# Four graph-attention layers on 16 graphs a core: last pair's graphs as separate steps, layer norm split between VectorE and GpSimd, new orders

### What does this kernel compute?

```python
def L0(x, adj):                       # L3 has the same form with its own weights
    fp = x @ fc_w.T + fc_b
    logits = (fp @ q_w + q_b) + (fp @ k_w + k_b).T
    masked = logits + (1.0 - adj) * -1e9
    masked = where(masked >= 0, masked, 0.01 * masked)
    return softmax(masked) @ fp + x

def L1(x, adj):
    scores = (x @ Wq + bq) @ (x @ Wk + bk).T / 16
    scores = where(adj == 0, -1e18, scores)
    attn = where(adj == 0, 0.0, softmax(scores))
    y = x + (attn @ x) @ Wc
    return (y - mean(y)) * rsqrt(var(y) + 1e-5) * gamma + beta

def L2(x, adj):                       # 8 heads of 32
    Q, K, V = x @ W_q + b_q, x @ W_k + b_k, x @ W_v + b_v
    scores = Q_h @ K_h.T / sqrt(32)
    scores += (x @ w_g[:256])[:, None] + (x @ w_g[256:])[None, :] + b_g + log(adj + 1e-9)
    return concat_h(softmax(scores) @ V_h) + x
```

### What was edited?

- From the minima of layer 2 on, pair 7 is done as two steps of one graph each, numbered 7 and 8 in the orders (`halves`, `span`, `whole`). All earlier steps of pair 7 and all steps of the other pairs keep both graphs.
- Layer 1's mask gets the row term added on GpSimd (`mask_and_row1`), and VectorE adds the scores and takes the minimum of the negated sum in one custom operation for each graph, in place of an addition and a reduction.
- The layer norm is `(y - mean) * rstd` on VectorE, then `* gamma` and `+ beta` as two GpSimd operations on both graphs; before, it was two VectorE operations for each graph. Layer 2's residual sum moves from VectorE to GpSimd.
- The rows gamma, beta, b_v and b_fc are loaded from DRAM by broadcast; before, TensorE spread them over the partitions and ScalarE copied them out. The constants' products take 2 matmuls in place of 12, layer 1's bias products 4 in place of 8 (a bias becomes a column of the combined weight).
- `o2` has two buffers for one; all five orders and the table of banks are new.

```diff
 SYNC_ORDER = """
-adj:2 xt:3 xt:4 x:2 ...
+adj:0 table:0 w0:0 adj:1 xt:1 xt:2 wk1:0 w2q:0 x:0 x:1 adj:2 wq1:0 xt:3 w1c:0 xt:4 adj:3 x:2 rows2:0 w2k:0 xt:5
+rows1:0 w3:0 x:3 w2v:0 xt:6 ...
...
 TENSOR_ORDER (its end)
-kb3:4 kt2:7 pt2_3:6 cb2:7 pt2_2:6 pt2_1:6 pt2_0:6 sc:7 pt3:4 xt3:5 pv3:4 pv2:6 p3:5 kb3:5 pt2_2:7 pt2_0:7 ot2:6
-pt2_3:7 pt2_1:7 xt3:6 pt3:5 pv2:7 pv3:5 ot2:7 p3:6 xt3:7 kb3:6 p3:7 kb3:7 pt3:6 pv3:6 pt3:7 pv3:7
+cb2:7 pt2_0:6 pt2_1:6 pt2_3:6 ot2:5 pt2_2:6 sc:7 pt3:4 xt3:5 pv2:6 pt2_2:7 pv3:4 p3:5 kb3:5 ot2:6 pt2_0:7 pt2_3:7
+pt2_1:7 pv2:7 pt2_2:8 pt2_0:8 pt3:5 xt3:6 pt2_1:8 ot2:7 pt2_3:8 pv3:5 pv2:8 p3:6 ot2:8 xt3:7 kb3:6 xt3:8 p3:7 p3:8
+pt3:6 kb3:7 kb3:8 pv3:6 pt3:7 pt3:8 pv3:7 pv3:8
...
+        def whole(pair):
+            return min(pair, LAST)
+        def halves(n, pair):
+            return range(G) if n < 3 or pair < LAST else (pair - LAST,)
+        def span(n, pair):
+            return slice(halves(n, pair)[0], halves(n, pair)[-1] + 1)
...
-            def masked_scores1(pair):
+            def scores_and_minima1(pair):
                 ready(dve, made["s1"], pair)
-                ready(dve, s["row1"], pair)
-                ready(dve, s["neg1"], pair)
+                ready(dve, s["mask1"], pair)
...
                 for g in range(G):
-                    last = dve.scalar_tensor_tensor(out=at(lk[1], pair)[:, g, :], in0=bank_of("s1", pair)[:, g * P:(g + 1) * P],
-                                                    scalar=at(row1, pair)[:, g:g + 1], in1=at(neg1, pair)[:, g, :],
-                                                    op0=ALU.add, op1=ALU.add)
+                    last = dve.tensor_tensor_reduce(
+                        at(lk[1], pair)[:, g, :], bank_of("s1", pair)[:, g * P:(g + 1) * P], at(neg1, pair)[:, g, :],
+                        -1.0, HUGE, ALU.add, ALU.min, at(nmax[1], pair)[:, g:g + 1])
                 last.then_inc(drained["s1"], 1)
...
-                dve.tensor_reduce(at(nmax[1], pair), at(lk[1], pair), AX_X, ALU.max, negate=True).then_inc(s["max1"], 1)
...
-            def scaled_deviation1(pair):
...
-            def layer_norm1(pair):
...
+            def normal_rows1(pair):
+                ready(dve, s["rstd1"], pair)
+                read_out(dve, s["scaled1"], pair, "gam1")
                 for g in range(G):
+                    last = dve.tensor_scalar(at(gam1, pair)[:, g, :], at(sum1, pair)[:, g, :], at(mean1, pair)[:, g, 0:1],
+                                             at(rstd1, pair)[:, g:g + 1], ALU.subtract, ALU.mult)
+                last.then_inc(s["normal1"], 1)
...
+            def mask_and_row1(pair):
+                ready(pool, s["row1"], pair)
+                ready(pool, s["neg1"], pair)
+                for g in range(G):
+                    last = pool.tensor_scalar(at(neg1, pair)[:, g, :], at(neg1, pair)[:, g, :], at(row1, pair)[:, g:g + 1], 1.0,
+                                              ALU.add, ALU.mult)
+                last.then_inc(s["mask1"], 1)
+            def scaled_rows1(pair):
...
+                ready(pool, s["normal1"], pair)
+                read_out(pool, s["x2_ready"], pair, "gam1")
+                pool.tensor_tensor(at(scaled1, pair), at(gam1, pair), row_of(GAMMA), ALU.mult).then_inc(s["scaled1"], 1)
+            def layer_norm1(pair):
+                ready(pool, s["scaled1"], pair)
...
+                pool.tensor_tensor(at(x2, pair), at(scaled1, pair), row_of(BETA), ALU.add).then_inc(s["x2_ready"], 1)
+            def residual_sum2(pair):
+                ready(pool, drained["ot2"], pair)
+                ready(pool, s["x2_ready"], whole(pair))
...
+                gs = span(3, pair)
+                pool.tensor_tensor(at(x3, pair)[:, gs], at(o2, pair)[:, gs], at(x2, pair)[:, gs], ALU.add)\
+                   .then_inc(s["x3_ready"], 1)
...
+            def load_rows(part, first, end):
+                return lambda pair: sp.dma_start(
+                    flat(rows[:, first:end]), ins["later_rows"][:, (first - GAMMA) * D:(end - GAMMA) * D].broadcast_to([P, (end - first) * D]))\
+                    .then_inc(s[f"rows{part}_loaded"], 16)
```

More of the change, by code:

```diff
@@ L33 @@
 FC_B0, GAMMA, BETA, BV2, B_FC3 = range(len(ROWS))
[L34 to L37, removed]
+LATER_ROWS = ROWS[GAMMA:]
+COLUMNS = ("L0_gnn_fc_b", "L3_gnn_b_fc", "L0_gnn_q_w", "L0_gnn_k_w", "L3_gnn_w_q", "L3_gnn_w_k",
+           "L1_gnn_bq", "L1_gnn_bk", "L2_gnn_b_q", "L2_gnn_b_k", "L2_gnn_w_g_rows", "L2_gnn_w_g_columns")
+B0, B3, Q_W0, K_W0, W_Q3, W_K3, BQ1, BK1, BQ2, BK2, GATE2, _ = range(len(COLUMNS))
+LEFT_RIGHT = ((B0, Q_W0, 2), (B3, W_Q3, 2), (BQ1, BK1, 1))
+N_CONST = sum(n for _, _, n in LEFT_RIGHT)
 SCALARS = ("L0_gnn_q_b", "L0_gnn_k_b", "L3_gnn_b_q", "L3_gnn_b_k", "L2_gnn_b_g")
@@ L98 @@
+ot2c:8 hi3:7 hi3:8 exp3:6 pt3c:6 exp3:7 exp3:8 pt3c:7 pt3c:8
 """
 VECTOR_ORDER = """
[L101 to L104, removed]
@@ L189, in steps, with sequence, banks_in @@
     return [(name, int(pair)) for name, pair in (word.split(":") for word in order.split())]
+def sequence(order, names):
+    return {step: n + 1 for n, step in enumerate(x for x in steps(order) if x[0] in names)}
+def banks_in(name, pair):
+    return 1 if name == "p3" and pair >= LAST else PRODUCTS[name]
 def bank_users():
@@ L195, in bank_users @@
         for name in BEGINS.get(step, (step,)):
-            for bank in range(BANKS[name][pair], BANKS[name][pair] + PRODUCTS[name]):
+            for bank in range(BANKS[name][pair], BANKS[name][pair] + banks_in(name, pair)):
                 if bank in holder:
@@ L205, in build_program @@
     used_before = bank_users()
+    hi_steps = sequence(SCALAR_ORDER, ("w0hi", "mhi", "chi", *(f"whi{i}" for i in range(len(LATER_WEIGHTS)))))
+    lo_steps = sequence(GPSIMD_ORDER, [f"wlo{i}" for i in range(len(LATER_WEIGHTS))])
+    setup_steps = sequence(VECTOR_ORDER, ("ones", "prods", "bkcol", "w0lo", "clo", "consts2"))
     with ExitStack() as ctx:
@@ L235, in build_program @@
         gate_const2 = sb("gate_const2", [P, G, 2])
+        products = sb("products", [P, C, N_CONST])
         row_const1 = sb("row_const1", [P, 1])
@@ L366, in _ @@
             for i, stored in enumerate(y_stored):
-                sp.wait_ge(stored, 16 * len(range(i, pairs, len(y_stored))))
+                sp.wait_ge(stored, 16 * sum(whole(pair) % len(y_stored) == i for pair in range(pairs + 1)))
         @block.tensor
@@ L371, in warm_up @@
             def warm_up(pair):
-                pe.wait_ge(s["ones_done"], 1)
+                pe.wait_ge(s["vector_setup"], setup_steps["ones", 0])
                 for _ in range(WARM):
@@ L391, in constant_products @@
             def constant_products(pair):
-                pe.wait_ge(s["table_loaded"], 16)
+                pe.wait_ge(s["vector_setup"], setup_steps["ones", 0])
+                pe.wait_ge(s["vector_setup"], setup_steps["prods", 0])
                 take_bank(pe, "cst", pair)
-                for i, (left, right) in enumerate(((FC_B0, Q_W0), (B_FC3, W_Q3), (BQ1, BQ1))):
-                    for c in range(C):
-                        last = pe.matmul(bank_of("cst", pair)[:, 2 * i:2 * i + 2],
-                                         column[:, c, left:left + 1].broadcast_to([P, P]), column[:, c, right:right + 2],
-                                         start=(c == 0), stop=(c == C - 1))
+                for c in range(C):
+                    last = pe.matmul(bank_of("cst", pair)[:, 0:N_CONST], ones[:], products[:, c, :], start=(c == 0), stop=(c == C - 1))
                 last.then_inc(made["cst"], 1)
@@ L404, in bias_products1 @@
                 pe.wait_ge(s["table_loaded"], 16)
-                pe.wait_ge(s["wq1_loaded"], 16)
                 pe.wait_ge(s["wk1_loaded"], 16)
                 take_bank(pe, "cst1", pair)
-                for i, name in enumerate(("wq1_t", "wk1_t")):
-                    for m in range(C):
-                        for c in range(C):
-                            first = (i * C + m) * 2
-                            last = pe.matmul(bank_of("cst1", pair)[:, first:first + 2],
-                                             staged[name][:, c, m * P:(m + 1) * P], column[:, c, BQ1:BQ1 + 2],
-                                             start=(c == 0), stop=(c == C - 1))
+                for m in range(C):
+                    for c in range(C):
+                        last = pe.matmul(bank_of("cst1", pair)[:, 2 * m:2 * m + 2],
+                                         staged["wk1_t"][:, c, m * P:(m + 1) * P], column[:, c, BQ1:BQ1 + 2],
+                                         start=(c == 0), stop=(c == C - 1))
                 last.then_inc(made["cst1"], 1)
@@ L434, in first_projection0, with first_logits0, direct_products @@
                 moved(pe, xt_loaded, pair)
-                for first, end in parts:
-                    if end == DX and pair == 0:
-                        pe.wait_ge(drained["sp0"], 1)
-                    for g in range(G):
-                        if first == 0:
```

(94 more changed lines are left out.)

352 lines of the change are left out of this document (176 added, 176 removed), and 64 rows, old and new, of tables (BANKS, PRODUCTS, RINGS).

### Where does the old version spend its time?

The page is one execution under the profiler, slowest core; times in us unless marked ns, Lnnn a source line. Parts: engine busy times, 40 slices in busy tenths (PEclk is TensorE's granted clock), DMA queues, the critical chain, the costliest instruction groups (busy, mean ns, idle before and its releaser), DMA issues.

```text
span 200.0 us, 5647 instructions; the slowest of 8 cores (196.7 to 200.0 us)
## 1 busy us (share of the span) xinstructions
PE 187.0 (93%) x1770; PEld 171.3 (86%) x1770; DVE 163.7 (82%) x646; ACT 146.2 (73%) x521; POOL 43.5 (22%) x49
## 2 busy tenths in 40 slices
PE   7979999989999999999999999999999999968772
PEld 7968999989989898999989989999989989746541
DVE  0344967999999799996899999997997998884862
ACT  2124568814699899799889985598989999998140
POOL 0050549570814004302142131200330100000000
PEclk9988999999999999999999999999999999999997
DMA  6793166010000310106000100010000010010103
GB/s 140 220 280 111 28 184 160 9 48 0 3 2 3 92 44 2 30 20 162 5 3 5 51 5 28 0 57 0 5 0 0 5 54 3 3 52 0 56 3 105
DMA packets 10030, 9.89 MB, mean 49 GB/s; under 512 B 656, under 2 KB 8976, under 8 KB 10000
## 3 DMA queue, kind: packets, MB, share of 16 engines
q1 hardware_dynamic: 9856, 9.26, 16.5%
q10 hardware_dynamic: 144, 0.26, 0.5%
HBM read 7.42 MB, written 2.10 MB: 48 GB/s over the span
## 4 chain that ended last, share of the span: by engine, by line
PE 53%; DVE 4%; issue 1%; ACT 1%; DVEq 0%
PE ps L450 23%; PE ps L532 7%; PE ps L567 5%; PE ps L463 4%; PE ps L582 4%; PE ps L556 3%; PE ps L522 2%; PE ps L512 2%; PE ps L543 2%; PE ps L593 1%; DVE x L1083 1%; DVE o_sb L1073 1%; DVE leaky_sb L912 0%; DVE leaky_sb L923 0%; DVE xlo L860 0%
## 5 line engine op out<-in xcount | busy, mean ns | idle before, releaser
L744 ACT ACTIVATE te_sb<-te_sb,nmax 128x128 f32<-128x128 f32 x128 | 49.6, 395 | 1.1 <-DVE nmax L1043 1.0
L1043 DVE CUSTOM_DVE_ANT_0 te_sb<-ps,pair_bias_sb 128x128 f32<-128x128 f32 x128 | 28.7, 285 | 1.9 <-PE ps L556 1.4
L691 ACT ACTIVATE e_sb<-leaky_sb,nmax 128x128 f32<-128x128 f32 x48 | 18.9, 396 | 12.5 <-DVE nmax L928 11.5
L744 ACT ACTIVATION_READ_ACCUMULATOR te_sb<-te_sb,nmax 128x1 f32 x128 | 24.8, 194 | 0.0
L677 ACT ACTIVATE xhi<-ps 128x512 fp32r<-128x512 f32 x24 | 14.3, 594 | 10.8 <-PE ps L463 10.3
L860 DVE TENSOR_TENSOR xlo<-ps,xhi 128x512 fp32r<-128x512 f32 x24 | 16.5, 686 | 4.2 <-ACT xhi L677 4.1
L567 PE MATMUL ps<-table,te_sb 128*128 128x128 f32 x128 | 17.7, 274 | 1.2 <-DVE leaky_sb L912 1.2
L532 PE MATMUL ps<-fp_sb,pt_sb 128*128 128x256 f32 x64 | 16.9, 386 | 1.0 <-ACT pt_sb L701 0.9
L724 ACT ACTIVATE ptm_sb<-ps 128x512 f32<-128x512 f32 x32 | 17.6, 595 | 0.2
L1168 POOL TENSOR_TENSOR rstd_sb<-veps_sb,minus_half 128x2 f32<-128x2 f32 x8 | 6.2, 776 | 51.4 <-DVE veps_sb L1006 51.4
L567 PEld LDWEIGHTS ps<-table,te_sb 128*128 128x128 f32 x128 | 14.5, 141 | 2.2 <-issue 1.8
(11 more groups left out here) (129 smaller groups left out, 529.2 us busy)
## 6 DMA issues: line engine op xcount, KB each, us to landing
x<-in_x SPq DMA_DIRECT2D x8, 256.0 KB, 5.0
out<-y SPq DMA_DIRECT2D x8, 256.0 KB, 2.1
xt<-in_x_turned SPq DMA_DIRECT2D x7, 256.0 KB, 4.9
adj<-in_adj SPq DMA_DIRECT2D x8, 128.0 KB, 3.3
w_2v<-in_W_v_and_gate SPq DMA_DIRECT2D x1, 258.0 KB, 9.5
xt<-in_x_turned ACTq DMA_DIRECT2D x1, 256.0 KB, 3.9
w<-in_fc_w_t SPq DMA_DIRECT2D x1, 256.0 KB, 5.3
te_sb<-in_Wq_t SPq DMA_DIRECT2D x1, 256.0 KB, 7.7
```

What stands on the lines that cost most here:

```text
L691: last = act.activation(at(e[n], pair)[:, g, :], at(lk[n], pair)[:, g, :], ACT.Exp, bias=at(nmax[n], pair)[:, g:g + 1], accum_out=at(rsum[ ...
L744: last = act.activation(at(te2, pair)[:, j, c, g, :], at(te2, pair)[:, j, c, g, :], ACT.Exp, scale=-1.0, bias=at(nmax2, pair)[:, j, c, g:g ...
L1043: last = dve.tensor_tensor_reduce(at(te2, pair)[:, j, c, g, :], bank_of(f"sc{j}", pair)[:, (c * G + g) * P:(c * G + g + 1) * P], at(pair_b ...
```

### What were the times without the change?

| | before |
| --- | --- |
| time, median of 3 runs | 203.67 us (201.78 to 204.4) |
| time of the profiled execution | 201.76 us |
| span of its slowest core (core 6) | 200.0 us |
| spans of all cores | 196.7 to 200.0 us |
| TensorE busy | 187.0 us (93%) |
| VectorE busy | 163.7 us (82%) |
| ScalarE busy | 146.2 us (73%) |
| GpSimd busy | 43.5 us (22%) |
| moved by DMA | 9.89 MB |

### Faster or slower?

The edit saved 3.6% of the run time.

| | before | after |
| --- | --- | --- |
| time, median | 203.19 us (4 runs) | 194.64 us (4 runs, 194.28 to 195.06) |
| ratio to before | | 0.9637, interval 0.9602 to 0.9672 |
| profiled execution, time / span of its slowest core | 201.76 / 200.0 us | 195.06 / 193.3 us |
| spans of all cores | 196.7 to 200.0 us | 190.4 to 193.3 us |

The kernel became 3.6% faster. Medians are over all executions; the ratios leave out the few in which the cores of one die showed a lower clock throughout and took some per cent longer.

The account below looks back on a forecast made before the run. The prediction took TensorE to bound the kernel through its middle, with gains mostly at the two ends, where it waits on chains. It took 3.5 + 1.5 + 0.8 = 5.8 us off 203.67: 197.9 us, range 193.5 to 202.0 us.

Parts of the forecast that it names:

- The end: Serial chain after the last pair's normalised heads, 11.0 us: separate steps for the two graphs take 3.5 us off.
- The start: Ahead of the middle: eight of 18 spreading matmuls go, bias products shrink, broadcast loads give part back; 1.5 us off.
- The middle: VectorE gets cheaper passes, GpSimd gains three a pair; with TensorE nearly full this brings 0.8 us, the rest becomes slack.
- the forecast's bound of 1.2 us: From 40 to 80 us, VectorE work taken away is worth at most the 1.2 us in which TensorE idled.
- The way to the other side: GpSimd's 1.36 us passes ahead of layer 2 and 3's transposes stop TensorE 0.9 us in eight pairs, 7 us: 205 us.

Follow-up runs that it names:

- the one attempt: The kernel before with only its orders and banks moved, by a search on a model of the engines, no operation changed: 209.07 us, ratio 1.0348.

### Why was the prediction right, and where its terms were off?

Forecast were 197.9 us, in a range of 193.5 to 202.0 us; measured were 194.64 us against 203.19 us. The direction and the range held, the gain was 8.5 us for 5.8 us. The main cause of what was measured is the relief of VectorE together with orders that are built on it: VectorE's work fell from 163.7 to 146.7 us, and with mask, layer norm and residual sum put back on VectorE alone, the changed kernel took 203.29 us, where the kernel before took 202.05 us. How much of this is the relief and how much the orders isn't separated: in another pair of orders, in which the changed kernel itself took 202.72 us, the same work put back took 203.44 us, and the old operations weren't tried in orders that suit them better than their own (the one attempt took 209.07 us). Two other parts go with it. TensorE's preparation shrank: with its spreading and bias products repeated as often as before, and the constants' products twice as often as before, the changed kernel took 200.3 us. And the last pair was split: added alone to the kernel before, the split gave 200.09 us against 201.44 us. These prices are each taken in another kernel and don't sum.

Layer 2's scores of the first and of the last pair part the kernel into a start, a middle and an end. On a core at full clock the time fell by 6.3 us: 2.7 us in the start, 1.0 us in the middle and 2.6 us in the end, with the same work counted in each. Beside the 1.5, 0.8 and 3.5 us that were forecast, the sum of 5.8 us lies near it by luck in part, as a start priced too small and an end priced too large cancel.

**The end (forecast 3.5 us).** The argument was that the last pair's chain is serial and halves with the graphs. The mechanism was right: from the last transposes to the end of y the chain went from 9.6 to 6.9 us, and its last projection from 1.73 us for 12 matmuls to 0.99 us for 6. The term was too large. On a core at full clock, the stretch from the last scores to the end went from 28.4 to 25.8 us, 2.6 us, and only 1.4 us of it are the split's.

**The start (forecast 1.5 us).** It priced the matmuls that go: eight spreading matmuls, 1.6 us, and about half a microsecond for the bias products, less something for the loads. On a core at full clock about 1.9 us of TensorE's work went, and 0.75 us of waiting with it, 2.7 us; repeated, more of these matmuls than the kernel before had cost 1.3 and 1.6 us on the two cores at full clock. The step that failed is that the start was priced on matmuls alone. It left out the clock: with the repeats the granted clock of one core fell to 0.50 and 0.64 between 10 and 20 us, and its first scores came 5.6 us later than on a core at full clock. A run of the kernel before had 5.9 cores of 8 with a lowered mean clock, one of the changed kernel 0.5, and the time is that of the slowest core. The trace before shows it: its slowest core is at 0.84 and 0.81 in these ten microseconds, four of the eight cores at a mean of 0.986 or 0.987, and those four were the longest, 199.2 to 200.0 us. That the smaller preparation alone kept the clock up isn't shown: the kernel before in other orders, with its whole preparation, had no core below 1.00 in the first 80 us of its trace. Part of the start is VectorE's too: with its work put back, the first scores came 2.3 us later on the same core.

The Trainium skill, page "TensorE: Matmul & The Clock Gate", section "What's actually happening", says that a hardware monitor sets the clock by how busy TensorE has been, to one of two levels, 2.4 or 1.2 GHz. The trace agrees as to the levels: with the repeats, the five microseconds from 10 to 15 us had on the slowest core a granted clock of exactly 0.50, which is 1.2 GHz. Its section "HAM oscillation — how this bites in real kernels" puts the fall down to idle gaps. The traces here don't bear that out as the whole cause. With the repeats, core 0 was idle for the 1.04 us before its first matmul and then not at all up to 15 us, and its clock fell to 0.50:

```profile
10.00:15.00 5.00, 5.00 (x21) 4.64 (x20) 0.21 (x2) 0.08 (x1) 2.69 (x4) 0.50 0.67 180
```

The slowest core had 0.39 us of idle after its warm-up, the first matmuls on a tile of ones, then ran tiny products of 5 columns for 3.4 us, and fell to 0.50 as well; a core that stayed at full clock ran the same products with 0.15 us of idle ahead of them. What tips it wasn't tried.

**The middle (forecast 0.8 us, by the step that VectorE's work is worth at most the 1.2 us in which TensorE idled).** As a difference of the two traces it was 1.0 us at equal work, as forecast. As a judgement of what VectorE's work is worth it failed in the changed kernel's orders, which leave TensorE no hole and count on VectorE's slack: put back there, the work made the middle 3.8 us longer and the start 2.3 us, in many waits of TensorE of up to 0.8 us each. How much of these some 8 us better orders would win back stays open: the kernels whose orders were moved to find it out lost 8 us already with all operations of the change kept (202.72 us), and beside that one the same work put back cost 0.7 us (203.44 us), which is not clear of noise and within the forecast's bound of 1.2 us.

**The way to the other side (205 us, GpSimd's serial passes stopping TensorE 0.9 us a pair).** The passes took 1.28 to 1.31 us, near the 1.36 us assumed, but TensorE waited for their results 1.3 us in the whole kernel (1.1 us for the residual sum, 0.2 us for the layer norm, core 0), not 7 us. The new orders had put other pairs' work in between. Where they hadn't, it did wait: with the last pair in one step and the old order of the end, 2.9 us for the residual sum in the end alone.

### What carries over to other kernels?

The idle time of the fullest engine bounds what a change wins in the order as it stands; what slack elsewhere is worth once the order is redone can be more, and needs a run of its own. Undoing a part in a hand-fitted order measures the fit along with the part, so cut the kernel by marks that all variants share and read each stretch. Before work is repeated to price it, count how often it stood in the kernel before, in the program and not in the trace, where one of these products is two instructions. Read the granted clock of every core in the start, and not only of one: the time is set by the core on which it fell. An order found with a model is a guess until it has run: the one tried here lost 8 us.

### What did the runs show of the hardware?

VectorE's layer norm operation on two SBUF operands took three times as long when it met GpSimd. Timeline of VectorE (a pair of operations, then the second of them alone) and of GpSimd, kernel before, core 6 (start us, us, what), and the durations of the second operation of the layer norm (least, median, longest, ns):

```profile
40.78 1.91 DVE L1015 SCALAR_TENSOR_TENSOR gam_sb<-sum_sb,mean_sb,rows 128x256 f32<-128x256 f32 x2
```

```profile
41.17 1.51 DVE L1015 SCALAR_TENSOR_TENSOR gam_sb<-sum_sb,mean_sb,rows 128x256 f32<-128x256 f32 x1
```

```profile
40.94 1.46 POOL L1160 TENSOR_TENSOR xt_sb<-xhi,xlo 128x512 f32<-128x512 f32 x1 [0.34 <-DVE xlo L860]
```

```profile
L1028 DVE SCALAR_TENSOR_TENSOR x<-gam_sb,rstd_sb,rows x16: 470/480/1497, 43.6 to 159.1; 128x256 f32<-128x256 f32 x16
```

In the changed kernel the one that replaces both, with one SBUF tensor and two columns of scalars:

```profile
L1072 DVE TENSOR_SCALAR gam_sb<-sum_sb,mean_sb,rstd_sb x16: 402/456/799, 36.2 to 151.8; 128x256 f32<-128x256 f32 x16
```

Two such operations took 1.91 us while GpSimd ran from 40.94 to 42.40 us; at the median of 0.48 us each it would be about 1 us. Of the 16 pairs of such operations in the kernel before four overlapped a GpSimd tensor_tensor on 128x512 for over half a microsecond and took 1.91, 2.36, 1.89 and 1.43 us; the other twelve took 0.86 to 0.93 us. So the change took more off VectorE than the operations' own length, by some 4 us on this core. The Trainium skill, page "SBUF — State Buffer", section "SBUF: two separate sides", says that a VectorE operation with two SBUF inputs and a GpSimd operation that reads SBUF exclude each other for a whole instruction; the 1.91 us beside GpSimd's 1.46 us agree with it, and how much of the gain is due to it wasn't isolated.

TensorE's clock stood at half for stretches of the first 20 us without TensorE being idle in them (busy 5.00 of 5.00 us at a granted clock of 0.50), on some cores of a program and not on others that ran the same instructions.
